# Cross attention: distance terms as two 64-row sides of TensorE's array, one PSUM bank per half of the queries

## The chip, the cores and the metric

The kernel runs on one core of one Trainium2 chip. The metric is the device time of one launch in microseconds (us), as the median of several runs. The profile is one execution, recorded by the hardware profiler.

## What is computed

There are 16 batches of 128 tokens by 128 features. The whole program is a cross attention with box distances, a quantised feed-forward network, an mLSTM layer and a mixture of experts. The change is in the first of these. Cut to what matters, in the reference:

```python
emb = box_relational_embedding(boxes)        # b, n, m, 8: sin and cos of 100*log distances
g = relu(einsum('bnmd,hd->bhnm', emb, Wg) + bg[None, :, None, None])
q = (queries @ Wq.T + bq).reshape(b, nq, 16, 64).transpose(0, 2, 1, 3)
k = (keys @ Wk.T + bk).reshape(b, nk, 16, 64).transpose(0, 2, 1, 3)
v = (values @ Wv.T + bv).reshape(b, nk, 16, 64).transpose(0, 2, 1, 3)
a = einsum('bhqd,bhkd->bhqk', q, k) / sqrt(64)
mn = softmax(log(clip(g, 1e-6, None)) + a, axis=-1)
out = einsum('bhqk,bhkd->bqhd', mn, v).reshape(b, nq, 1024) @ Wo.T + bo
```

## The kernel before

All 16 heads of a batch are worked on in four units of four heads (`UN` = 4, `HG` = 4). Units 0 and 1 are the even and odd heads of the first eight, units 2 and 3 those of the last eight; two such units are a pair. `over_batches` runs `slots(b, par, half)` for each batch, where `par` is the parity of the batch. Each engine has its own `slots`, which is its order of work written out by hand; nothing but semaphores ties the engines together. Work of two batches is interleaved: while batch b is in its scores, the last products of batch b-1 and the projections of b+1 are done.

On TensorE a batch is, in order: `scores(0)` (float32, 64 rows of contraction, with an identity product that subtracts the row maxima), `maxima(1)` (bf16, 64 rows), `geometry` of unit 0, `pv` of unit 2 of the batch before, both halves of `v_proj`, `geometry` 1, `pv` 3 of the batch before, `att_turn`, the first half of the next batch's q and k, `scores(1)`, `geometry` 2, `pv` 0, `att_turn`, the next batch's `maxima(0)`, `geometry` 3, `pv` 1, the second half of k and q, `out_proj`. `geometry` writes the distance terms of one unit for all 128 queries to `psG`. The number before the clip has two parts. A product with the tables `spin` and `spun` covers the terms that split into a query and a key factor (L900, 512 columns). Twelve products of 128 columns each (L903) cover the rest: the embedding lies with four groups `g` of 32 queries, so that its 128 rows are 4 kinds of terms times 32 queries, and `kron2` spreads a head's weights over 32 columns; three products per group give float16 halves their precision.

ScalarE takes the exponentials from `psS` (L1079, a pair in two instructions), the high float16 halves of the values (`v_hi`, L1033) and of the weighted probabilities (`gprob_hi`, L1045), `attT_out` (L1040), the bias of q (`q_out`, L1027), and shares of the next batches' embedding: squares, logarithms and copies in one parity, sines in the other, with table loads between. VectorE takes `neg_max` (L1134), `weigh` (L1141: maximum of `psG` and a floor, times `prob`), `normalise` (L1148, L1151: divides by the row sum), `v_lo` (L1162), `k_out` (L1158), `residual` (L1169) and its share of the embedding, among it `distance` (L1178, four instructions) and the range reduction (L1190, L1197). GpSimd makes the low halves (`low_gprob`, L824; `low_emb`, L818).

PSUM has eight banks: `psG`, `psV`, `psM` twice (maxima), `psS` twice (scores), and `aux` twice, which the projections, the transposes and the output product share. `prob`, `gprob` and `gprob2` hold two units each, so a unit's slot is taken again two units later.

Of the kernel before, what the change touches and what calls it, by code (L numbers as in the profile page):

```python
# [25 lines left out]
GN = P // NG  # L26
# [188 lines left out]
def prepare_phase(nc, T, sb, scope, x_sb, ctx_sb, ctxT2, ident, identb, bnst, mv, rstd, steps,  # L215
# [41 lines left out]
    wgk = sb("wgk", [H0, 4, GN], F32, scope)  # L257
# [55 lines left out]
    def half_of_kinds(a):  # L313

        return kinds[:, :, 2 * GN * a:2 * GN * a + 2 * GN].rearrange("p b (t n) -> p b t n", n=GN)

    def columns_of_places():

        return place[:, :, 0:2].unsqueeze(3).to_broadcast([P, B, 2, GN])
# [5 lines left out]
    with nc.Block() as block:  # L325
# [138 lines left out]
        def _(dve):  # L464
# [7 lines left out]
            v.tensor_copy(repeat[:].rearrange("p g (k n) -> p g k n", n=GN),  # L472
                          ident[:].rearrange("p (g n) -> p g n", n=GN).unsqueeze(2)
                          .to_broadcast([P, NG, NG, GN])).then_inc(repeat_ready, 1)
# [34 lines left out]
            for k in range(2):  # L509
                order.add(v.tensor_copy(wgk[:, 2 * k:2 * k + 2], wgh[:, 4 * k:4 * k + 2].unsqueeze(2)  # L510
                                        .to_broadcast([H0, 2, GN])))
# [5 lines left out]
            order.add(v.tensor_reduce(shift[:], ident[:, P // 2:], AX.X, ALU.add))  # L517
# [108 lines left out]
        def _(pe):  # L626
# [3 lines left out]
            pe.wait_ge(repeat_ready, 1)  # L630
# [23 lines left out]
            nc.tensor.transpose(wgp_psum, wgk[:].rearrange("h k n -> h (k n)"),  # L654
# [66 lines left out]
def attention_loop(nc, T, sb, scope, x_sb, ctxT2, identb, ident, bnst, mv, later, steps,  # L721
# [13 lines left out]
    prob = sb("prob", [P, 2, HG, P], F32, scope)  # L735
    gprob = sb("gprob", [P, 2, HG, P], F32, scope)
    gprob2 = sb("gprob2", [P, 2, 2, HG, P], F16, scope)
# [36 lines left out]
    def unit(a, u):  # L774

        return a[:, heads(u)[0]:heads(u)[-1] + 1:2]

# [10 lines left out]
    with nc.Block() as block:  # L788
# [18 lines left out]
        def _(pool):  # L807
# [13 lines left out]
            def low_gprob(b, u):  # L821
                pool.wait_ge(gphi_ready, UN * b + u + 1)
                gated()
                nc.gpsimd.tensor_tensor(gprob2[:, u % 2, 1], gprob[:, u % 2], gprob2[:, u % 2, 0],  # L824
                                        ALU.subtract).then_inc(gplo_ready, 1)
# [19 lines left out]
        def _(pe):  # L845
# [8 lines left out]
            def transposed_proj(k, src, b, half, into, done):  # L854

                for j in range(4):
                    c = 4 * half + j
                    for w_part, x_part in ((0, 0), (0, 1), (1, 0)):
                        mm = mm_(aux[into][:, j], wT2[:, k, w_part, c], src[:, x_part, b],  # L859
                                 start=(j == 0 and w_part + x_part == 0),  # L860
                                 stop=(j == 3 and w_part == 1), skip_group_check=True)
# [8 lines left out]
            def v_proj(b, half, into):  # L870
                for n, (x_part, w_part) in enumerate(((0, 0), (0, 1), (1, 0))):
                    mm = mm_(aux[into][:], ctxT2[:, x_part, b], wT2[:, 2, w_part, 4 * half:4 * half + 4],
# [3 lines left out]
            def maxima(par, pair):  # L876

                for j in range(HG):
                    for odd in range(2):
                        h = heads(2 * pair + odd)[j]  # L880
                        mm = mm_(psM[odd][:, j], upper(qT[rows_of(h), par, h // 2]),  # L881
# [17 lines left out]
            def geometry(b, par, half, u):  # L899
                mm_(psG[:], spin[:, b], unit(spun[:, half], u), start=True, stop=False, skip_group_check=True)  # L900
                for g in range(NG):
                    for e_part, w_part in ((0, 0), (0, 1), (1, 0)):
                        mm = mm_(psG[:, :, GN * g:GN * g + GN], emb2[:, par, e_part, g],  # L903
                                 unit(kron2[:, w_part], u), start=False,
                                 stop=(g == NG - 1 and e_part == 1), skip_group_check=True)
                mm.then_inc(geo_psum, 1)

            def pv(par, u):
                v = psV[:].rearrange("p a m -> p (a m)")
                for j, h in enumerate(heads(u)):  # L910
                    for p_part, v_part in ((0, 0), (0, 1), (1, 0)):
                        mm = mm_(v[:, j * (DK + 1):(j + 1) * (DK + 1)], gprob2[:, u % 2, p_part, j],  # L912
# [4 lines left out]
            def att_turn(par, half, into):  # L917
                for j in range(4):
                    c = 4 * half + j
                    mm = nc.tensor.transpose(aux[into][:, j], att[:, par, 2 * c:2 * c + 2], ident[:])  # L920
                mm.then_inc(attT_psum, 1)

            def out_part(bank, chunks):
                for c in chunks:
                    mm = mm_(bank[:, 0], attT[:, c], woT[:, c], start=(c == 0), stop=(c == CH - 1))  # L925
                return mm

            def out_proj(into):
                out_part(aux[into], range(CH)).then_inc(op_psum, 1)
# [12 lines left out]
            k_proj(0, 1, 1)  # L942
            maxima(0, 0)

            def slots(b, par, half):
# [7 lines left out]
                scores(par, 0)  # L953
                maxima(par, 1)
# [31 lines left out]
                if not first:  # L986
                    pe.wait_ge(att_ready, UN * b)
                    att_turn(nxt, 1, 1)
# [19 lines left out]
            att_turn((B - 1) % 2, 0, 1)  # L1008
# [3 lines left out]
            out_part(psM[0], range(0, CH // 2))  # L1012
            wait_pv(B - 1, 3)
            pv((B - 1) % 2, 3)
            pe.wait_ge(x1_ready, B - 1)
            pe.wait_ge(att_ready, UN * B)
            att_turn((B - 1) % 2, 1, 0)
            pe.wait_ge(attT_ready, 2 * B)
            out_part(psM[0], range(CH // 2, CH)).then_inc(op_psum, 1)

        @block.scalar
        def _(act):
            def q_out(b, par, half, frm):
                act.wait_ge(qp_psum, 2 * b + half + 1)
                for j in range(4):
                    c = 4 * half + j
                    ins = nc.scalar.activation(qT[:, par, c], aux[frm][:, j], ACT.Identity, bias=biasT[:, c:c + 1])  # L1027
                ins.then_inc(q_ready, 1)

            def v_hi(b, par, half):  # L1030
# [3 lines left out]
                               aux[half][:].rearrange("p a m -> p (a m)").rearrange("p (h e) -> p h e", e=DK)  # L1034
                               ).then_inc(vhi_ready, 1)

            def attT_out(b, half, frm):
                act.wait_ge(attT_psum, 2 * b + half + 1)
                after(act, op_psum, b)
                nc.scalar.copy(attT[:, 4 * half:4 * half + 4], aux[frm][:]).then_inc(attT_ready, 1)  # L1040

            def gprob_hi(b, u):
                act.wait_ge(gprob_ready, UN * b + u + 1)
                after(act, pv_psum, UN * b + u - 1)
                nc.scalar.copy(gprob2[:, u % 2, 0], gprob[:, u % 2]).then_inc(gphi_ready, 1)  # L1045
# [27 lines left out]
            q_out(0, 0, 0, 0)  # L1073
            q_out(0, 0, 1, 0)

            def exponentials(b, u):
                act.wait_ge(score_psum, UN * b + u + 1)
                after(act, gprob_ready, UN * b + u - 1)
                nc.scalar.activation(prob[:, u % 2], psS[u % 2][:], ACT.Exp,  # L1079
                                     scale=DK ** -0.5 / W_UP ** 2).then_inc(prob_ready, 1)  # L1080

            def slots(b, par, half):
# [11 lines left out]
                if not first:  # L1094
                    attT_out(b - 1, 0, 0)
                gprob_hi(b, 1)
                if not last:
                    q_out(b + 1, 1 - par, 0, 1)
# [1294 lines left out]
```

## Time and profile before

| | |
|---|---|
| Median of 3 runs | 563.91 us (563.46 to 566.45) |
| The profiled execution: span from first to last instruction | 563.5 us |
| PE (TensorE) busy | 457.3 us, 81% |
| DVE (VectorE) busy | 424.2 us, 75% |
| ACT (ScalarE) busy | 379.5 us, 67% |
| POOL (GpSimd) busy | 229.6 us, 41% |
| Attention loop, in the trace | from about 56.9 to 335 us |

In the rows below PE is TensorE's matmul, PEld its weight load, and PEclk the clock that was granted, as a share of full speed. Matmuls are pipelined: one that is recorded as 0.22 us long can be followed by the next after 0.06 us. The pace is read from the starts. In a timeline, neighbouring instructions of one kind are merged, with their count behind an x, and an idle time stands in brackets with what ended it.

### The profile page before, as it was taken

To read this page: it belongs to the slowest core of one execution; us is meant where nothing else is said; L and a number is where in the kernel's file an instruction comes from. 1 tells how busy PE (TensorE), PEld (TensorE's weight loads), DVE (VectorE), ACT (ScalarE), POOL (GpSimd) and SP (SyncE) were. 2 spreads that over 40 slices of the span, in tenths; PEclk is the share of its full clock that TensorE was granted. 3 is DMA by queue.
4 is the path that set the end of the run, shared out by engine and by line. 5 is a ranking of instruction groups with operands and counts; after the bars stand their busy time and mean duration, and the time that the engine had idled before them with its cause. 6 is when DMAs were issued, how large, how long until landed. Compare 5 with 4: busy or idle time off the path is not lost. (4 is left out here: it accounts for less than half of the span.)

```text
span 563.5 us, 15069 instructions
## 1 busy us (share of the span) xinstructions
PE 457.3 (81%) x5685; PEld 342.1 (61%) x5685; DVE 424.2 (75%) x1003; ACT 379.5 (67%) x704; POOL 229.6 (41%) x213
## 2 busy tenths in 40 slices
PE   6257789999999999999999967464497804999997
PEld 5245577887878888788887763143254503466665
DVE  7976768887787887877887759875389787866665
ACT  4575577787888878887787447865397713855453
POOL 3640444324242441423324214012699940366562
PEclk9558989999999999999999996575555555999999
DMA  9202400000000000000000006003200000000001
GB/s 224 82 0 69 99 2 2 2 3 0 0 0 0 0 2 2 1 0 0 0 0 1 2 2 100 14 2 86 41 2 2 3 0 1 1 1 20 20 1 39
DMA packets 19239, 11.67 MB, mean 21 GB/s; under 512 B 10064, under 2 KB 17128, under 8 KB 19192
## 3 DMA queue, kind: packets, MB, share of 16 engines
q1 hardware_dynamic: 18220, 10.07, 8.0%
q0 software_dynamic: 384, 0.60, 0.5%
q8 instruction: 30, 0.49, 0.4%
q10 hardware_dynamic: 588, 0.36, 0.2%
q14 instruction: 17, 0.14, 0.1%
HBM read 6.64 MB, written 1.05 MB: 14 GB/s over the span
## 5 line engine op out<-in xcount | busy, mean ns | idle before, releaser
L824 POOL TENSOR_TENSOR gprob<-gprob 128x512 f16<-128x512 f32 x64 | 74.8, 1169 | 139.5 <-ACT gprob L1045 139.4
L1141 DVE SCALAR_TENSOR_TENSOR gprob<-psG,prob 128x512 f32<-128x512 f32 x64 | 44.0, 687 | 19.5 <-ACT prob L1079 13.2
L1045 ACT CAST gprob<-gprob 128x512 f16<-128x512 f32 x64 | 39.6, 619 | 23.7 <-DVE gprob L1141 23.6
L903 PEld LDWEIGHTS psG<-kron,emb 128*128 128x128 f16 x768 | 48.7, 98 | 9.2
L903 PE MATMUL psG<-kron,emb 128*128 128x128 f16 x768 | 53.8, 220 | 0.0
L1134 DVE TENSOR_REDUCE negmax<-psM 128x4 bf16<-128x512 f32 x64 | 43.6, 682 | 11.6 <-PE psM L881 11.6
L2120 POOL TENSOR_TENSOR inter<-inter 128x512 f16<-128x512 f32 x30 | 34.7, 1159 | 23.7 <-ACT inter L2172 23.7
L1079 ACT ACTIVATE prob<-psS 128x512 f32<-128x512 f32 x64 | 34.6, 592 | 13.0 <-PE psS L895 12.9
L1027 ACT ACTIVATE qT<-aux,biasT 128x128 f32<-128x128 f32 x128 | 36.5, 368 | 8.0 <-PE aux L859 8.0
L891 PE MATMUL psS<-qT,kT 64*128 64x128 f32 x512 | 37.2, 284 | 5.7 <-ACT qT L1027 4.0
L2165 ACT ACTIVATE act_g<-psEG 128x512 f32<-128x512 f32 x32 | 19.1, 597 | 30.7 <-PE psEU L2287 30.2
L1857 POOL TENSOR_TENSOR cmat<-cmat 128x512 f16<-128x512 f32 x32 | 38.4, 1229 | 2.2 <-ACT cmat L1932 1.9
L2250 DVE TENSOR_TENSOR prod<-act_g,psEU 128x512 f32<-128x512 f32 x32 | 22.0, 687 | 22.7 <-ACT act_g L2165 22.6
L818 POOL TENSOR_TENSOR emb<-wave,emb 128x512 f16<-128x512 f32 x15 | 17.4, 1159 | 51.6 <-ACT emb L1071 51.6
L891 PEld LDWEIGHTS psS<-qT,kT 64*128 64x128 f32 x512 | 31.3, 187 | 9.7 <-issue 4.0
L912 PE MATMUL psV<-vx,gprob 128*128 128x65 f16 x768 | 34.2, 194 | 0.0
L1158 DVE TENSOR_TENSOR kT<-aux,biasT 128x512 f32<-128x512 f32 x32 | 22.0, 688 | 14.2 <-PE aux L859 14.2
L859 PE MATMUL aux<-xT,wT 128*128 (+1 forms) x384 | 28.6, 224 | 4.8 <-PEq L325 2.7
L1958 DVE SCALAR_TENSOR_TENSOR cmat<-psMS,decay 128x512 f32<-128x512 f32 x32 | 20.7, 684 | 15.5 <-ACT decay L1927 15.0
L925 PE MATMUL aux<-woT,attT 128*128 128x128 f32 x240 | 30.8, 281 | 1.6
L925 PEld LDWEIGHTS aux<-woT,attT 128*128 128x128 f32 x240 | 27.9, 191 | 4.0 <-DVE kT L1158 4.0
L1151 DVE TENSOR_TENSOR att<-psV,rsum 128x256 f32<-128x256 f32 x64 | 27.1, 424 | 3.9
(366 smaller groups left out, 1206.7 us busy)
## 6 DMA issues: line engine op xcount, KB each, us to landing
kS<-ctxT SPq DMA_DIRECT2D x24, 64.0 KB, 2.3
out_dram<-x_sb SPq DMA_DIRECT2D x4, 256.0 KB, 2.3
qS<-qT SPq DMA_DIRECT2D x12, 64.0 KB, 3.0
raw<-in_L_xattn_Wq_dram SPq DMA_DIRECT2D x1, 512.0 KB, 9.8
raw<-in_L_xattn_Wk_dram SPq DMA_DIRECT2D x1, 512.0 KB, 7.5
raw<-in_L_xattn_Wv_dram SPq DMA_DIRECT2D x1, 512.0 KB, 7.7
raw<-in_L_xattn_Wo_dram SPq DMA_DIRECT2D x1, 512.0 KB, 7.2
w<-in_L_ffn_w_dram SPq DMA_DIRECT2D x2, 256.0 KB, 2.8
```

The source lines that it names most:

```text
L824: nc.gpsimd.tensor_tensor(gprob2[:, u % 2, 1], gprob[:, u % 2], gprob2[:, u % 2, 0], ALU.subtract).then_inc(gplo_ready, 1)
L891: mm_(psS[odd][:, j], kT[rows_of(h), par, h // 2], qT[rows_of(h), par, h // 2], start=(j == 0), stop=False, skip_group_check=True)
L903: mm = mm_(psG[:, :, GN * g:GN * g + GN], emb2[:, par, e_part, g], unit(kron2[:, w_part], u), start=False, stop=(g == NG - 1 and e_part == ...
L912: mm = mm_(v[:, j * (DK + 1):(j + 1) * (DK + 1)], gprob2[:, u % 2, p_part, j], vx2[:, par, v_part, h], start=(j == 0 and p_part + v_part = ...
L925: mm = mm_(bank[:, 0], attT[:, c], woT[:, c], start=(c == 0), stop=(c == CH - 1))
L1027: ins = nc.scalar.activation(qT[:, par, c], aux[frm][:, j], ACT.Identity, bias=biasT[:, c:c + 1])
L1045: nc.scalar.copy(gprob2[:, u % 2, 0], gprob[:, u % 2]).then_inc(gphi_ready, 1)
L1079: nc.scalar.activation(prob[:, u % 2], psS[u % 2][:], ACT.Exp, scale=DK ** -0.5 / W_UP ** 2).then_inc(prob_ready, 1)
L1134: v.tensor_reduce(negmax[:, u % 2], psM[u % 2][:], AX.X, ALU.max, negate=True).then_inc(negmax_ready, 1)
L1141: v.scalar_tensor_tensor(out=flat(gprob[:, u % 2]), in0=flat(psG[:]), scalar=1e-6 * G_UP, in1=flat(prob[:, u % 2]), op0=ALU.max, op1=ALU.m ...
L1857: nc.gpsimd.tensor_tensor(cmat2[:, b % 3, 1, g], cmat[:, b % 2, g], cmat2[:, b % 3, 0, g], ALU.subtract).then_inc(clo_ready, 1)
L2120: nc.gpsimd.tensor_tensor(inter2[:, ring, 1], inter[:, ring], inter2[:, ring, 0], ALU.subtract).then_inc(lo_ready, 1)
```

## The change

`geometry` now works on a pair of units at once, eight heads. The queries are split into two halves of 64, called sides. Each side has a bank of its own, `psG[z]`, of eight heads by 64 queries. The rows of the embedding are arranged so that rows 0 to 63 belong to side 0 and rows 64 to 127 to side 1 (`repeat`, `shift`, `wgk` and `kron` are made accordingly, with `GN` = 16 queries a group instead of 32). The small products contract over 64 rows and alternate between the two sides. Their number per batch stays 48, of 128 columns each; that of the 512-column products stays four, each now for eight heads by 64 queries.

`weigh`, `gprob_hi` and `low_gprob` still run four times a batch, but each now takes eight heads by 64 queries. A `weigh` needs both exponentials of its pair, and a `pv` needs both low halves of its pair. `prob`, `gprob` and `gprob2` hold two pairs. The second bank of `psG` is paid for by the maxima: `psM` goes, `aux` has three banks, and the maxima are written to these, two of the three, between projections and transposes. The order of work on TensorE and VectorE is changed accordingly: geometry runs once behind `maxima(1)` and once behind `scores(1)`; both `neg_max` and both `weigh` of a pair stand next to each other.

```diff
-GN = P // NG
+SIDES = 2
+GN = P // (NG * SIDES)
+PAIR = 2 * HG
...
-    psG, psV = bank("psG"), bank("psV")
-    psM = [bank("psM0"), bank("psM1")]
+    psV = bank("psV")
+    psG = [scope.enter_context(nc.psum_tensor(f"psG{z}", [P, PAIR, P // SIDES], F32)) for z in range(SIDES)]
     psS = [bank("psS0"), bank("psS1")]
-    aux = [bank("aux0"), bank("aux1")]
+    aux = [bank("aux0"), bank("aux1"), bank("aux2")]
+    psM = [[aux[2], aux[0]], [aux[0], aux[1]]]
+    psO = aux[0][:, 0]
...
-            def geometry(b, par, half, u):
-                mm_(psG[:], spin[:, b], unit(spun[:, half], u), start=True, stop=False, skip_group_check=True)
+            def geometry(b, par, half, pair):
+                def of_pair(a):
+
+                    return a[:, PAIR * pair:PAIR * pair + PAIR].rearrange("p (j o) n -> p o j n", o=2)
+
+                for z in range(SIDES):
+                    mm_(psG[z][:], spin[:, b], side(of_pair(spun[:, half]), z), start=True, stop=False,
+                        skip_group_check=True)
                 for g in range(NG):
                     for e_part, w_part in ((0, 0), (0, 1), (1, 0)):
-                        mm = mm_(psG[:, :, GN * g:GN * g + GN], emb2[:, par, e_part, g],
-                                 unit(kron2[:, w_part], u), start=False,
-                                 stop=(g == NG - 1 and e_part == 1), skip_group_check=True)
-                mm.then_inc(geo_psum, 1)
+                        end = g == NG - 1 and e_part == 1
+                        for z in range(SIDES):
+                            rows = slice(z * P // SIDES, (z + 1) * P // SIDES)
+                            mm = mm_(psG[z][:, :, GN * g:GN * g + GN], emb2[rows, par, e_part, g],
+                                     of_pair(kron2[rows, w_part]), start=False, stop=end, skip_group_check=True)
+                            if end:
+                                mm.then_inc(geo_psum, 1)
...
-                pe.wait_ge(gplo_ready, UN * b + u + 1)
+                pe.wait_ge(gplo_ready, UN * b + 2 * (u // 2) + 2)
...
-            q_proj(0, 0, 0)
-            k_proj(0, 0, 1)
+            q_proj(0, 0, aux[2])
+            k_proj(0, 0, aux[0])
+            q_proj(0, 1, psS[0])
+            k_proj(0, 1, aux[1])
             pe.wait_ge(q_ready, 1)
-            q_proj(0, 1, 0)
             pe.wait_ge(k_ready, 1)
-            k_proj(0, 1, 1)
             maxima(0, 0)
...
                 scores(par, 0)
+                after(pe, x1_ready, b - 1)
                 maxima(par, 1)
...
-                after(pe, x1_ready, b - 1)
-                v_proj(b, 0, 0)
-                v_proj(b, 1, 1)
-                pe.wait_ge(gprob_ready, UN * b + 1)
-                geometry(b, par, half, 1)
+                v_proj(b, 0, aux[2])
+                pe.wait_ge(negmax_ready, UN * b + 3)
+                v_proj(b, 1, aux[0])
                 if not first:
                     wait_pv(b - 1, 3)
                     pv(nxt, 3)
+                    pe.wait_ge(negmax_ready, UN * b + 4)
+                    att_turn(nxt, 0, aux[1])
+                if not last:
                     pe.wait_ge(v_ready, 2 * b + 1)
-                    att_turn(nxt, 0, 0)
-                if not last:
+                    q_proj(b + 1, 0, aux[2])
                     pe.wait_ge(v_ready, 2 * b + 2)
-                    q_proj(b + 1, 0, 1)
-                    after(pe, attT_ready, 2 * b - 1)
-                    k_proj(b + 1, 0, 0)
+                    k_proj(b + 1, 0, aux[0])
...
                 pe.wait_ge(gprob_ready, UN * b + 2)
-                geometry(b, par, half, 2)
+                geometry(b, par, half, 1)
                 wait_pv(b, 0)
                 pv(par, 0)
+                if not first:
+                    pe.wait_ge(att_ready, UN * b)
+                    pe.wait_ge(attT_ready, 2 * b - 1)
+                    att_turn(nxt, 1, aux[1])
...
-                pe.wait_ge(gprob_ready, UN * b + 3)
-                geometry(b, par, half, 3)
                 wait_pv(b, 1)
                 pv(par, 1)
                 if not last:
-                    k_proj(b + 1, 1, 0)
                     after(pe, attT_ready, 2 * b)
-                    q_proj(b + 1, 1, 1)
+                    k_proj(b + 1, 1, aux[1])
+                    pe.wait_ge(negmax_ready, UN * (b + 1) + 1)
+                    q_proj(b + 1, 1, aux[2])
                 if not first:
                     if not last:
-                        pe.wait_ge(k_ready, 2 * (b + 1) + 2)
+                        pe.wait_ge(negmax_ready, UN * (b + 1) + 2)
                     pe.wait_ge(attT_ready, 2 * b)
-                    out_proj(0)
+                    out_proj()
...
             def weigh(b, u):
-                dve.wait_ge(prob_ready, UN * b + u + 1)
+                pair, z = divmod(u, SIDES)
+                dve.wait_ge(prob_ready, UN * b + 2 * pair + 2)
                 dve.wait_ge(geo_psum, UN * b + u + 1)
...
             def slots(b, par, half):
                 first, last = known(b, 0), known(b, B - 1)
                 neg_max(b, 2)
+                neg_max(b, 3)
                 weigh(b, 0)
+                weigh(b, 1)
                 if not first:
                     normalise(b - 1, 1 - par, 2)
-                neg_max(b, 3)
                 v_lo(b, par, 0)
                 v_lo(b, par, 1)
-                weigh(b, 1)
...
                 weigh(b, 2)
+                weigh(b, 3)
                 normalise(b, par, 0)
                 if not last:
                     neg_max(b + 1, 0)
-                weigh(b, 3)
-                if not last:
-                    k_out(b + 1, 1 - par, 1, 0)
                     neg_max(b + 1, 1)
+                    k_out(b + 1, 1 - par, 1)
```

## Rows read from the trace of the kernel before

**Rows 1.** The page, part 2: TensorE's busy tenths and granted clock, 40 slices.
```profile
PE   6257789999999999999999967464497804999997
...
PEclk9558989999999999999999996575555555999999
```

**Rows 2.** A window: PE, PEld, DVE, ACT, POOL busy us (instructions); clock; DMA.
```profile
180.00:200.00 20.00, 19.45 (x283) 15.88 (x282) 15.44 (x35) 16.95 (x32) 6.73 (x6) 1.00 0.00 0
```

**Rows 3.** Timeline of TensorE, batch from 178.35: start us, us, engine, line, operation.
```profile
178.35 1.16 PE L891 MATMUL psS<-qT,kT 64*128 64x128 f32 x16
179.44 0.62 PE L895 MATMUL psS<-identb,negmax 128*128 128x128 bf16 x8
180.00 0.41 PE L881 MATMUL psM<-kT,qT 64*128 64x128 bf16 x8
180.34 0.39 PE L900 MATMUL psG<-spun,spin 128*128 128x512 f16 x1
180.56 0.83 PE L903 MATMUL psG<-kron,emb 128*128 128x128 f16 x12
181.23 0.53 PE L912 MATMUL psV<-vx,gprob 128*128 128x65 f16 x12
181.60 1.46 PE L872 MATMUL aux<-wT,ctxT 128*128 128x512 f16 x6
...
186.55 1.16 PE L891 MATMUL psS<-qT,kT 64*128 64x128 f32 x16
187.65 0.62 PE L895 MATMUL psS<-identb,negmax 128*128 128x128 bf16 x8
188.11 0.38 PE L900 MATMUL psG<-spun,spin 128*128 128x512 f16 x1
...
195.57 0.68 PE L891 MATMUL psS<-qT,kT 64*128 64x128 f32 x7 [0.39 <-ACT qT L1027]
```

**Rows 4.** Timeline of TensorE, the batch before it.
```profile
161.60 1.16 PE L891 MATMUL psS<-qT,kT 64*128 64x128 f32 x16 [0.36 <-ACT qT L1027]
...
176.37 2.05 PE L925 MATMUL aux<-woT,attT 128*128 128x128 f32 x16
```

**Rows 5.** Timeline of ScalarE over the same stretch.
```profile
176.29 1.14 ACT L1027 ACTIVATE qT<-aux,biasT 128x128 f32<-128x128 f32 x4 [0.31 <-PE aux L859]
...
181.21 1.08 ACT L1079 ACTIVATE prob<-psS 128x512 f32<-128x512 f32 x2
...
190.69 0.58 ACT L1040 COPY attT<-aux 128x512 f32<-128x512 f32 x1
...
194.29 1.14 ACT L1027 ACTIVATE qT<-aux,biasT 128x128 f32<-128x128 f32 x4
...
197.26 1.09 ACT L1079 ACTIVATE prob<-psS 128x512 f32<-128x512 f32 x2
```

**Rows 6.** Timeline of VectorE, batch from 178.35.
```profile
181.84 0.69 DVE L1141 SCALAR_TENSOR_TENSOR gprob<-psG,prob 128x512 f32<-128x512 f32 x1 [0.71 <-ACT prob L1079]
182.45 0.17 DVE L1148 RECIPROCAL rsum<-psV 128x4 f32<-128x4 f32 x1
...
183.00 0.68 DVE L1134 TENSOR_REDUCE negmax<-psM 128x4 bf16<-128x512 f32 x1
...
188.84 0.69 DVE L1197 SCALAR_TENSOR_TENSOR whole<-whole,turns 128x512 f32<-128x512 f32 x1
```

**Rows 7.** Timeline of TensorE from 179.84 to 180.06, the first maxima.
```profile
180.00 0.23 PE L881 MATMUL psM<-kT,qT 64*128 64x128 bf16 x2
```

**Rows 8.** Timeline of VectorE, the batch before: its distances.
```profile
169.15 1.95 DVE L1178 TENSOR_SCALAR arg<-beta,alpha,gamma 128x128 f32 x4
```

**Rows 9.** Timeline of TensorE, scores of batch 0 and of batch 1.
```profile
56.88 0.38 PE L891 MATMUL psS<-qT,kT 64*128 64x128 f32 x2 [1.64 <-DVE negmax L1134]
...
75.73 0.38 PE L891 MATMUL psS<-qT,kT 64*128 64x128 f32 x2 [1.32 <-ACT qT L1027]
```

**Rows 10.** Busy time and granted clock in a window of batch 0.
```profile
71.00:72.00 1.00, 1.00 (x18) 1.00 (x16) 0.44 (x2) 0.00 (x0) 1.00 (x2) 0.50 0.00 0
```

More of the change, by code:

```diff
@@ L823, in low_gprob @@
                 gated()
-                nc.gpsimd.tensor_tensor(gprob2[:, u % 2, 1], gprob[:, u % 2], gprob2[:, u % 2, 0],
-                                        ALU.subtract).then_inc(gplo_ready, 1)
+                pair, z = divmod(u, SIDES)
+                nc.gpsimd.tensor_tensor(side(gprob2[:, pair, 1], z), side(gprob[:, pair], z),
+                                        side(gprob2[:, pair, 0], z), ALU.subtract).then_inc(gplo_ready, 1)
             def add_bias(t):
@@ L871, in v_proj @@
                 for n, (x_part, w_part) in enumerate(((0, 0), (0, 1), (1, 0))):
-                    mm = mm_(aux[into][:], ctxT2[:, x_part, b], wT2[:, 2, w_part, 4 * half:4 * half + 4],
+                    mm = mm_(into[:], ctxT2[:, x_part, b], wT2[:, 2, w_part, 4 * half:4 * half + 4],
                              start=(n == 0), stop=(n == 2))
@@ L876, in maxima @@
             def maxima(par, pair):
+                into = psM[pair]
                 for j in range(HG):
@@ L880, in maxima @@
                         h = heads(2 * pair + odd)[j]
-                        mm = mm_(psM[odd][:, j], upper(qT[rows_of(h), par, h // 2]),
+                        mm = mm_(into[odd][:, j], upper(qT[rows_of(h), par, h // 2]),
                                  upper(kT[rows_of(h), par, h // 2]), start=True, stop=True)
@@ L919, in att_turn, with out_part, out_proj @@
                     c = 4 * half + j
-                    mm = nc.tensor.transpose(aux[into][:, j], att[:, par, 2 * c:2 * c + 2], ident[:])
+                    mm = nc.tensor.transpose(into[:, j], att[:, par, 2 * c:2 * c + 2], ident[:])
                 mm.then_inc(attT_psum, 1)
-            def out_part(bank, chunks):
+            def out_part(into, chunks):
                 for c in chunks:
-                    mm = mm_(bank[:, 0], attT[:, c], woT[:, c], start=(c == 0), stop=(c == CH - 1))
+                    mm = mm_(into, attT[:, c], woT[:, c], start=(c == 0), stop=(c == CH - 1))
                 return mm
-            def out_proj(into):
-                out_part(aux[into], range(CH)).then_inc(op_psum, 1)
+            def out_proj():
+                out_part(psO, range(CH)).then_inc(op_psum, 1)
             def wait_pv(b, u):
                 pe.wait_ge(v_ready, 2 * b + u // 2 + 1)
-                pe.wait_ge(gplo_ready, UN * b + u + 1)
+                pe.wait_ge(gplo_ready, UN * b + 2 * (u // 2) + 2)
                 after(pe, att_ready, UN * b + u)
-            q_proj(0, 0, 0)
-            k_proj(0, 0, 1)
+            q_proj(0, 0, aux[2])
+            k_proj(0, 0, aux[0])
+            q_proj(0, 1, psS[0])
+            k_proj(0, 1, aux[1])
             pe.wait_ge(q_ready, 1)
-            q_proj(0, 1, 0)
             pe.wait_ge(k_ready, 1)
-            k_proj(0, 1, 1)
             maxima(0, 0)
@@ L1033, in v_hi @@
                 nc.scalar.copy(vx2[:, par, 0, 8 * half:8 * half + 8, 0:DK],
-                               aux[half][:].rearrange("p a m -> p (a m)").rearrange("p (h e) -> p h e", e=DK)
+                               aux[0 if half else 2][:].rearrange("p a m -> p (a m)").rearrange("p (h e) -> p h e", e=DK)
                                ).then_inc(vhi_ready, 1)
@@ L1039, in attT_out @@
                 after(act, op_psum, b)
-                nc.scalar.copy(attT[:, 4 * half:4 * half + 4], aux[frm][:]).then_inc(attT_ready, 1)
+                nc.scalar.copy(attT[:, 4 * half:4 * half + 4], frm[:]).then_inc(attT_ready, 1)
             def gprob_hi(b, u):
+                pair, z = divmod(u, SIDES)
                 act.wait_ge(gprob_ready, UN * b + u + 1)
-                after(act, pv_psum, UN * b + u - 1)
-                nc.scalar.copy(gprob2[:, u % 2, 0], gprob[:, u % 2]).then_inc(gphi_ready, 1)
+                after(act, pv_psum, UN * (b - 1) + 2 * pair + 2)
+                nc.scalar.copy(side(gprob2[:, pair, 0], z), side(gprob[:, pair], z)).then_inc(gphi_ready, 1)
             def square(g, par):
@@ L1162, in v_lo, with residual @@
                 v.tensor_tensor(vx2[:, par, 1, 8 * half:8 * half + 8, 0:DK],
-                                aux[half][:].rearrange("p a m -> p (a m)").rearrange("p (h e) -> p h e", e=DK),
+                                aux[0 if half else 2][:].rearrange("p a m -> p (a m)").rearrange("p (h e) -> p h e", e=DK),
                                 vx2[:, par, 0, 8 * half:8 * half + 8, 0:DK], ALU.subtract).then_inc(v_ready, 1)
-            def residual(b, bank=aux[0]):
+            def residual(b, frm=psO):
                 dve.wait_ge(op_psum, b + 1)
                 dve.wait_ge(x_biased, 4)
-                v.tensor_tensor(x_sb[:, b], x_sb[:, b], bank[:, 0], ALU.add).then_inc(x1_ready, 1)
+                v.tensor_tensor(x_sb[:, b], x_sb[:, b], frm, ALU.add).then_inc(x1_ready, 1)
                 dve.wait_ge(x1_ready, b + 1)
@@ L1199, in fraction @@
                                        op1=ALU.subtract).then_inc(frac_ready, 1)
-            k_out(0, 0, 0, 1)
-            k_out(0, 0, 1, 1)
+            k_out(0, 0, 0)
+            k_out(0, 0, 1)
             neg_max(0, 0)
@@ L1222, in slots @@
                 if not last:
-                    k_out(b + 1, 1 - par, 0, 0)
+                    k_out(b + 1, 1 - par, 0)
                 if par == 1 and made(b + 1):
@@ L1256, in _ @@
             aggregate(v, steps["dve"].on(dve), mv, bnst, range(B - 1))
-            residual(B - 1, psM[0])
+            residual(B - 1, aux[2][:, 0])
 def quantise_weights(nc, dve, order, later, stage):
```

87 lines of the change are left out of this document (44 added, 43 removed).

## The prediction

> **What bounds the kernel now.** I first read the page's slices: TensorE is busy at nine tenths or more, at full clock, through nearly all of the attention loop, slices 7 to 23 [rows 1]. A 20 us window confirms it: TensorE 19.45 us, VectorE 15.4, ScalarE 17.0, GpSimd 6.7 [rows 2]. So the loop looks TensorE-bound. Everything after about 335 us is untouched by the change, so the sum is made over the loop (56.9 to 335 us) alone.
>
> Then I read the timeline of one odd batch in order of starts [rows 3]. It runs from the scores product at 178.35 to the next one at 195.57: 17.22 us. The even batch before it began at 161.60 [rows 4], so it took 16.75; a pair of batches takes 33.97 us. Only one named idle time stands inside: 0.39 us for ScalarE's qT before the next scores [rows 3]. But the engines that feed TensorE are little behind it. ScalarE reaches the exponentials of the odd batch only at 181.21, 2.86 us after the scores began, since the even batch ends with qT at 176.29, a table load, two logarithms and another table load [rows 5]. At the end of the odd batch it goes attT at 190.69, a table load, sine, emb, gprob, qT at 194.29 and then releases the scores of the next batch [rows 5]. VectorE's order is fixed too [rows 6]. The question is what happens when TensorE gets shorter and these two chains don't.
>
> **What TensorE saves.** Before, a unit of four heads costs one 512-column product, 0.22 us from its start to the next, and twelve products of 128 columns, 0.67 us [rows 3]: 0.056 each. Four units: 3.56 us a batch. After, the number of 512-column products stays at four (0.88 us). The 48 small ones become 24 pairs of 64-row products in the two row halves. The trace has this form in the maxima: two products stand at 0.23 us, eight at 0.41 [rows 7, 3], so each further pair costs 0.06 us (0.058 by the starts), hardly more than one full product. Twelve pairs are 0.70 us. Going over between 128-row and 64-row work has a price as well: the eight identity products take 0.46 us up to 128-row work (187.65 to 188.11) and 0.56 up to the maxima (179.44 to 180.00), so 0.1 us to go in; the maxima's 0.34 for four pairs leaves 0.1 us to come out [rows 3]. Geometry of a pair of units is then 0.44 + 0.70 + 0.2 = 1.33 us, two a batch 2.67. Saved: 3.56 - 2.67 = 0.89 us a batch, 14.2 us over 16 batches, if nothing else were late.
>
> **What the new order costs.** The geometry product of units 1 and 3 was also filler. In the old order weigh(0) is followed by normalise of the last batch's unit 2, while TensorE does the values and then geometry 1; only then does it need normalise 2 for pv(3). In the new one neg_max(3) and weigh(1) stand before that normalise, weigh(0) waits for both exponentials, and geometry 1 is gone from in between. All times below count from the start of the batch's scores.
>
> Odd batch. TensorE: scores and identity 1.65, maxima 1.99, geometry 3.31, pv(2) 3.68 (0.37, from 181.23 to 181.60 [rows 3]), values 4.97 (each half three products of 512 columns, 0.65). VectorE: exponentials from 2.86 to 3.94, weigh(0) 4.0, weigh(1) 4.6, normalise(2) 5.2, done 5.9, with 0.61 for a weigh and 0.55 to 0.7 for a normalise [rows 6]. So pv(3) starts at about 5.95, a stall of 1.0 us. Where ScalarE's tail of the even batch comes 0.2 to 0.3 later (below), it is 6.25. The transposes and the two projections follow, and scores(1) begins at 8.35 to 8.65; before it was 186.55 - 178.35 = 8.20 [rows 3]. The first half saves nothing.
>
> Second half: identity done at 10.2, geometry 11.5. weigh(2) needs that and VectorE's 2.2 us of range reduction (before it ended with 188.84 + 0.6, at 11.1 [rows 6]; now behind k_out at 9.4, at 11.6): 11.65. weigh(3) 12.25, normalise(0) 12.85, done 13.5, and pv(1) waits for it: TensorE is ready at 12.8, a stall of 0.8. On ScalarE: gprob 12.35, attT 12.9 (before 12.34), then the same table load, sine, emb, gprob and qT as in [rows 5], which take 4.9 us from the start of attT to the scores: 17.77. The odd batch goes from 17.22 to 17.77, +0.55.
>
> Even batch. Here the exponentials come at 1.7 (197.26 against 195.57 [rows 3, 5]) to 2.8, so weigh(0) waits for the geometry, 3.45; weigh(1) 4.05, normalise(2) 4.66 to 5.4, pv(3) 5.45: a stall of 0.5. scores(1) at 7.85, 0.3 earlier than before. That is lost again: ScalarE must square the distances, VectorE takes 1.95 us for them after normalise(3), as it did from 169.15 [rows 8], now from 7.45 against 7.55. Exponentials at 10.05 as before, both needed: weigh(2) 11.15, weigh(3) 11.75, normalise(0) 12.36, done 13.05. TensorE was ready for pv(1) at 11.98: 1.1 us of stall. The projections, 1.34, and the output product, 1.98 (176.37 to 178.35 [rows 3, 4]), bring the scores to 16.79, against 16.75. ScalarE's tail is 0.3 later.
>
> What is hidden: the prologue of VectorE has one copy more, early, and GpSimd's kron work halves, both ahead of long waits, so 0; if uncovered under 1 us. The weigh, hi and lo operations keep their number and size (64-column runs instead of whole tiles); I take 0, with 5% of VectorE's 0.69 (0.03 x 64 = 2 us) as the upper bound. The maxima now wait for the residual two batches back; it comes about 0.9 us into the batch and is needed at 1.65, so 0. The shared banks delay nothing either: each neg_max ends 0.5 us or more before its bank is rewritten.
>
> **The sum.** Seven odd batches (1 to 13) at +0.55: +3.9. Seven even ones (2 to 14) at +0.04: +0.3. Start: the four projections no longer wait for q and k, -0.3, and batch 0, which now runs from 56.88 to 75.73 [rows 9], hangs on VectorE's distances; afterwards its second weigh follows the first at once, -0.9. Last batch and drain: the 1.0 us stall at pv(1) isn't covered by anything, +1.0. Together +4.0 us. The profiled execution spans 563.5 us, 0.4 under the median of 563.91, so 567.5 and, as a median, 567.9. The 14 us saved on TensorE turn into waits at two places a batch.
>
> **The rivals.**
> 1. The saving survives (faster). TensorE remains the bound, and the stalls at pv(3) and pv(1) stay under about 0.4 us a batch together. For it: 19.45 of 20 us busy [rows 2]. Against: normalise sits behind two weighs in both places. It decides where exponentials or distances come 1 us earlier than I place them. 14.2 less what small stalls take, some 3: about 552 us.
> 2. Even. Errors of 0.3 us a batch in my walk through the order cancel the 4 us: 561 to 566.5. Nothing speaks against it but the signs of my terms.
> 3. The clock falls. In batch 0, after TensorE had waited for VectorE, the granted clock was 0.50 in the window from 71 us [rows 10], the lower level of 1.2 GHz. With 1.6 to 1.9 us of stall a batch the same can happen in the loop. A product of 128 columns then takes twice its 0.056 us; some 30 products in such a stretch make about 1.5 us, and six to ten falls 577 to 583. Against: the old loop, whose odd batches wait 0.39 us [rows 3], shows nine tenths or more in every slice from the seventh to the twenty-third [rows 1].
> 4. The halves don't overlap (the change doesn't do what it says): the weight loads stay 48 a batch, and if they take turns, a pair costs 0.112, geometry 0.65 us more per pair of units, 1.3 a batch, of which stalls hide half: +10 on my sum, 578. Against: the maxima's pitch [rows 7]. A moving operand in runs of 16 elements instead of 32 is the part that no row shows; between 0.058 and 0.112 I take the near row. The Trainium skill has the rule behind this rival ("TensorE: Matmul & The Clock Gate", "LDWEIGHTS (loading the stationary operand)"): a load's time goes by its columns, and fewer rows don't shorten it. By that rule the 48 loads keep their old price and this change saves nothing on them; the trace bears it out for one load and not for the pace, since the maxima pass two loads in 0.058 us [rows 7].
>
> **Chances.** Forecast (566 to 572) 0.42, rival 1 0.20, rival 2 0.23, rival 3 0.10, rival 4 0.05. About 0.5% (2.8 us) is what a measurement tells from no change. Faster: rival 1 and a quarter of rival 2, 0.26. Same: the rest of rival 2 and a quarter of the forecast, 0.28. Slower: 0.46. The bounds of the unknown costs are -3 (walk) to +2 (strides) around 568. To leave out no more than 2 in 10 the range goes from 554, into rival 1, to 575; the forecast's own is 564 to 572.
>
> **What would show it.** Right: geometry of a pair of units at 1.3 us between its first 512-column product and what follows; pv(3) and pv(1) idle before, released by VectorE's att; TensorE's busy share in 160 to 300 us down from 97% to about 91%; odd batches at 17.8, even at 16.8 us. Wrong: a pair of batches under 33.2 us, or a clock under 1.00 between 90 and 320 us, or small products at 0.1 us a pair.

## The result and the profile after

The changed kernel takes 571.1 us (568.5 to 573.1, 4 runs) against 563.9 us: ratio 1.0104, 95% interval 1.0079 to 1.0128. It is about 1% slower, 7.2 us in the medians. The forecast was 567.9 us, with 554 to 575 as its range and a chance of 0.46 for slower. The profiled execution spans 570.0 us, 6.5 more than the one before.

First the page of the changed kernel, part 2 (it answers to [rows 1]), then its busy time in the window of [rows 2], with the same columns.

```profile
PE   6366688988989898989989876555497804999997
...
PEclk9657979999999999999999895575555555899999
```

```profile
180.00:200.00 20.00, 17.45 (x276) 13.93 (x276) 14.71 (x35) 17.57 (x33) 5.74 (x5) 1.00 0.00 0
```

TensorE's busy time has fallen from 19.45 to 17.45 us in 20, at full clock. The work has become shorter and the time hasn't: the rest is waiting. The timeline of TensorE in one odd batch shows where. It answers to [rows 3].

```profile
179.91 1.16 PE L904 MATMUL psS<-qT,kT 64*128 64x128 f32 x16
181.01 0.62 PE L908 MATMUL psS<-identb,negmax 128*128 128x128 bf16 x8
181.56 0.40 PE L894 MATMUL aux<-kT,qT 64*128 64x128 bf16 x8
181.90 0.60 PE L918 MATMUL psG<-spun,spin 128*128 128x512 f16 x2
182.43 0.84 PE L925 MATMUL psG<-kron,emb 64*128 64x128 f16 x24
183.21 0.54 PE L934 MATMUL psV<-vx,gprob 128*128 128x65 f16 x12
183.59 1.46 PE L884 MATMUL aux<-wT,ctxT 128*128 128x512 f16 x6
186.19 0.53 PE L934 MATMUL psV<-vx,gprob 128*128 128x65 f16 x12 [1.15 <-DVE att L1172]
...
188.46 1.16 PE L904 MATMUL psS<-qT,kT 64*128 64x128 f32 x16
...
192.25 0.40 PE L894 MATMUL aux<-kT,qT 64*128 64x128 bf16 x8
193.72 0.53 PE L934 MATMUL psV<-vx,gprob 128*128 128x65 f16 x12 [1.06 <-DVE att L1172]
...
195.42 2.00 PE L947 MATMUL aux<-woT,attT 128*128 128x128 f32 x16
197.76 0.49 PE L904 MATMUL psS<-qT,kT 64*128 64x128 f32 x4 [0.34 <-ACT qT L1047]
```

The geometry of a pair of units runs from 181.90 to 183.21: 1.31 us. The two big products take 0.53 with the passage from 128-row to 64-row work, the 24 small ones 0.78 with the passage back. Before, the same eight heads took 1.77. But both pv products wait for `att`, which VectorE's `normalise` writes, 1.15 and 1.06 us. VectorE in the same batch (answers to [rows 6]):

```profile
184.21 1.29 DVE L1163 SCALAR_TENSOR_TENSOR gprob<-psG,prob 128x512 f32<-128x512 f32 x2 [0.92 <-ACT prob L1100]
185.41 0.17 DVE L1169 RECIPROCAL rsum<-psV 128x4 f32<-128x4 f32 x1
185.62 0.42 DVE L1172 TENSOR_TENSOR att<-psV,rsum 128x256 f32<-128x256 f32 x1
...
191.04 0.69 DVE L1218 SCALAR_TENSOR_TENSOR whole<-whole,turns 128x512 f32<-128x512 f32 x1
191.65 1.28 DVE L1163 SCALAR_TENSOR_TENSOR gprob<-psG,prob 128x512 f32<-128x512 f32 x2
192.85 0.17 DVE L1169 RECIPROCAL rsum<-psV 128x4 f32<-128x4 f32 x1
193.14 0.42 DVE L1172 TENSOR_TENSOR att<-psV,rsum 128x256 f32<-128x256 f32 x1
```

Both times it is two weighs (x2), then the normalise, and 0.15 us after its end the pv. The first pair waits for ScalarE's exponentials, which an odd batch gets late (183.09, 3.18 us after the scores; 2.86 before, [rows 5]):

```profile
179.34 1.28 ACT L1074 ACT_TABLE_LOAD   x1
180.63 1.15 ACT L1074 ACTIVATE arg<-arg 128x512 f32<-128x512 f32 x2
181.80 1.28 ACT L1138 ACT_TABLE_LOAD   x1
183.09 1.09 ACT L1100 ACTIVATE prob<-psS 128x512 f32<-128x512 f32 x2
```

By the starts of the scores the whole loop divides as follows. Odd and even are means over batches 2 to 13; "last" is batch 15 with the drain, up to the first product of the next stage. All are us; the parts are of one profiled execution each, the last column is the median of all runs. Batch 14 is left out of the table: it went from 16.48 to 16.34 with the change.

| kernel | batch 0 | batch 1 | even | odd | last | median us |
|---|---|---|---|---|---|---|
| before | 18.85 | 18.00 | 16.73 | 17.22 | 21.56 | 563.9 |
| changed | 19.04 | 19.13 | 16.56 | 17.89 | 24.07 | 571.1 |
| e1 | 18.08 | 19.56 | 16.19 | 17.67 | 21.50 | 563.2 |
| e2 | 19.20 | 18.50 | 16.56 | 17.18 | 22.55 | 564.8 |
| e3 | 18.20 | 18.49 | 16.19 | 16.67 | 21.50 | 556.4 |
| e4 | 21.57 | 19.58 | 17.02 | 18.06 | 22.54 | 576.0 |
| e5 | 18.98 | 16.65 | 16.95 | 16.71 | 21.57 | 563.3 |
| e6 | 20.99 | 18.95 | 16.74 | 17.13 | 21.63 | 566.0 |
| e7 | 18.84 | 18.32 | 16.12 | 17.90 | 22.10 | 564.8 |
| e8 | 17.03 | 17.48 | 17.05 | 16.16 | 21.50 | 556.5 |

The loop's start moved about as well, from 53.7 to 57.0 us over these ten executions, with nothing changed ahead of it in the experiments. A difference of 1 us there says nothing. Batches 0 and 1 are uncertain too, since the granted clock fell in one of them in all ten executions, for a shorter or longer time.

The clock at the two ends of the loop matters for reading this table. Windows of the changed kernel, then of the one before; the third figure from the end is the granted clock:

```profile
75.00:80.00 5.00, 4.78 (x58) 3.71 (x58) 2.53 (x5) 4.87 (x7) 0.57 (x1) 0.63 0.00 0
...
325.00:330.00 5.00, 5.00 (x66) 4.02 (x64) 1.10 (x3) 2.19 (x4) 1.40 (x2) 0.71 0.01 3
```

```profile
75.00:80.00 5.00, 4.27 (x62) 3.31 (x63) 2.47 (x6) 4.94 (x9) 0.57 (x1) 1.00 0.00 0
...
325.00:330.00 5.00, 4.64 (x62) 4.34 (x62) 3.09 (x10) 3.59 (x5) 2.32 (x2) 1.00 0.00 0
```

A value between 0.50 and 1.00 means that a part of the window ran at 1.2 GHz and the rest at 2.4. In batch 0 the clock fell in both kernels [rows 10]. In the kernel before it was back at full by 75 us, ahead of the scores of batch 1; in the changed kernel it wasn't. In batch 15 it fell in the changed kernel alone, of the ten kernels in the table. Its TensorE had waited for VectorE ahead of both falls:

```profile
71.14 0.53 PE L934 MATMUL psV<-vx,gprob 128*128 128x65 f16 x12 [2.50 <-DVE att L1172]
...
75.22 2.08 PE L904 MATMUL psS<-qT,kT 64*128 64x128 f32 x16 [1.32 <-ACT qT L1047]
77.23 1.03 PE L908 MATMUL psS<-identb,negmax 128*128 128x128 bf16 x8
...
324.54 0.82 PE L934 MATMUL psV<-vx,gprob 128*128 128x65 f16 x12 [1.61 <-DVE att L1172]
325.17 1.10 PE L942 MATMUL aux<-ident,att 128*128 128x128 f32 x4
326.20 1.96 PE L904 MATMUL psS<-qT,kT 64*128 64x128 f32 x16
```

In the kernel before, the product that answers to the first line:

```profile
71.38 0.87 PE L912 MATMUL psV<-vx,gprob 128*128 128x65 f16 x12
```

In the changed kernel the scores of batch 1 took 2.0 us up to the identity products, and one of the two scores of batch 15 1.9, instead of 1.09. In e2, described below, batch 15 has the same order of work and the same wait, and the clock stayed:

```profile
319.79 0.53 PE L934 MATMUL psV<-vx,gprob 128*128 128x65 f16 x12 [1.61 <-DVE att L1176]
320.16 0.63 PE L942 MATMUL aux<-ident,att 128*128 128x128 f32 x4
320.72 1.16 PE L904 MATMUL psS<-qT,kT 64*128 64x128 f32 x16
```

There the last part of the loop takes 22.55 us, in the changed kernel 24.07. In e4, too, the wait there was 1.6 us, and the clock stayed. So in that profiled execution the last part is 2.5 us longer than before by 1.5 us of clock and 1.0 us of waiting. In how many of the changed kernel's runs the clock fell there is not known, since one was profiled.

### The profile page after: what moved, and what is told of

Read it like the earlier page. It is cut to its first block and busy times, and to the rows that moved or that the text cites. A ratio compares the mean times of both kernels' runs of the same rounds, so it can differ in the third digit from the quotient of the medians.

```text
span 570.0 us, 15088 instructions
## 1 busy us (share of the span) xinstructions
PE 442.8 (78%) x5685; PEld 319.5 (56%) x5685; DVE 424.1 (74%) x1004; ACT 378.3 (66%) x704; POOL 228.8 (40%) x213
## 5 line engine op out<-in xcount | busy, mean ns | idle before, releaser
L1163 DVE SCALAR_TENSOR_TENSOR gprob<-psG,prob 128x512 f32<-128x512 f32 x64 | 41.2, 685 | 19.0 <-ACT prob L1100 14.0
L934 PEld LDWEIGHTS psV<-vx,gprob 128*128 128x128 f16 x768 | 27.5, 98 | 42.4 <-issue 27.4
L1155 DVE TENSOR_REDUCE negmax<-aux 128x4 bf16<-128x512 f32 x64 | 41.1, 683 | 12.8 <-PE aux L894 12.8
L904 PE MATMUL psS<-qT,kT 64*128 64x128 f32 x512 | 38.9, 293 | 5.2 <-ACT qT L1047 3.8
L904 PEld LDWEIGHTS psS<-qT,kT 64*128 64x128 f32 x512 | 32.9, 196 | 9.6 <-issue 5.5
L947 PE MATMUL aux<-woT,attT 128*128 128x128 f32 x256 | 32.4, 279 | 1.0 <-ACT attT L1060 1.0
L947 PEld LDWEIGHTS aux<-woT,attT 128*128 128x128 f32 x256 | 29.9, 192 | 1.3 <-ACT attT L1060 1.3
L2307 PE MATMUL psEG<-xTe,moe_w 128*128 128x512 f16 x108 | 30.5, 393 | 0.0
L2307 PE MATMUL psEU<-xTe,moe_w 128*128 128x512 f16 x108 | 30.5, 392 | 0.0
```

What stands on the lines that cost most here:

```text
L904: mm_(psS[odd][:, j], kT[rows_of(h), par, h // 2], qT[rows_of(h), par, h // 2], start=(j == 0), stop=False, skip_group_check=True)
L947: mm = mm_(into, attT[:, c], woT[:, c], start=(c == 0), stop=(c == CH - 1))
L1155: v.tensor_reduce(negmax[:, u % 2], psM[u // 2][u % 2][:], AX.X, ALU.max, negate=True).then_inc(negmax_ready, 1)
L1163: v.scalar_tensor_tensor(out=side(gprob[:, pair], z), in0=psG[z][:], scalar=1e-6 * G_UP, in1=side(prob[:, pair], z), op0=ALU.max, op1=ALU. ...
L2307: mm = mm_(banks[bank][:], w2[:, kind, w_part, e], xT2[:, x_part, TG * t:TG * t + TG], start=(w_part + x_part == 0), stop=(w_part == 1))
```

## The experiments

All ratios are to the kernel before, which ran beside them on the same chip, one chip for e1 to e4 and another for e5 to e8, with medians of 564.9 and 564.7 us. Between the two groups the ratios are to be compared.

**e1: normalise back between the weighs.**

```diff
                 weigh(b, 0)
-                weigh(b, 1)
                 if not first:
                     normalise(b - 1, 1 - par, 2)
+                weigh(b, 1)
...
                 weigh(b, 2)
-                weigh(b, 3)
                 normalise(b, par, 0)
+                weigh(b, 3)
```

> The changed kernel, with VectorE's normalise moved back between the two weighs at both places (weigh 0, normalise 2, weigh 1; weigh 2, normalise 0, weigh 3). Theory: the time is lost because each normalise stands behind two weighs. Then pv(3) and pv(1) start 0.6 us earlier; the even batch gains 0.6 us, the odd one 0.35 (the first projection then waits for v_lo), about 0.95 a pair of 34.4, in all some 6 us: 564 to 566 us. Rival, ScalarE's table loads set the pace: the normalise only fills idle time, 569 to 572. Rival, the price lies in the shared banks or in going between 64 and 128 rows: no change either, 569 to 572.

Measured: 563.2 us, ratio 0.9961 (0.9946 to 0.9976). That is a little under the expected 564 to 566. Moving two normalises, with no operation added or taken away, gives back the whole loss and a little more. Both rivals fall: waits that come from banks or from the passage between 64 and 128 rows would have stayed. In the table even batches gain 0.37 us and odd ones 0.22, less than the 0.6 and 0.35 expected. These two alone are 3.5 us over batches 2 to 13, more than the 3.0 that the change had cost there. The last batch with the drain gains 2.6, but 1.5 of it is the clock, which didn't fall there in e1.

**e2: two table loads early.**

```diff
                 exponentials(b, 3)
+                if par == 1 and made(b + 1):
+                    nc.scalar.preload_act_table(ACT.Sin)
                 gprob_hi(b, 2)
...
                 gprob_hi(b, 3)
+                if par == 0 and made(b + 2):
+                    nc.scalar.preload_act_table(ACT.Ln)
                 if not last:
                     q_out(b + 1, 1 - par, 1, aux[2])
```

> The changed kernel, with two of ScalarE's table loads asked for earlier, in its idle time: the sine table before the high half of unit 2 in odd batches, the logarithm table before the q bias in even ones. No other order is changed. Theory of the walk: the exponentials of odd batches come 1.3 us earlier, pv(3) there 0.85, and the next scores no longer wait for qT (0.4): the odd batch goes from 17.85 to about 16.6 us, the even one stays at 16.5, some 9 us in all: about 562. Rival, normalise alone sets the pace: 569 to 572.

Measured: 564.8 us, ratio 0.9996 (0.9976 to 1.0015). The odd batch goes from 17.89 to 17.18, not to 16.6. Its first half came out as said (scores(1) at 7.79 instead of 8.55 us). In the second the wait for qT went, but pv(1) then waited 1.6 us for VectorE's `att`, so the time came out at 564.8 and not at the expected 562. One wait had hidden the other.

**e3: both edits.**

> Both edits together: normalise between the weighs and the two table loads early. If both waits are on the path in turn, a pair of batches takes 31.8 to 32.3 us instead of 34.4, in all 552 to 557 us, which would be faster than the kernel before the change. If they are the same wait seen twice, no better than the better of the two alone, about 562.

Measured: 556.4 us, ratio 0.9835 (0.9811 to 0.9860). The time lies in the expected range; a pair of batches takes 32.9 us, where 31.8 to 32.3 was said. From the ratios (1.0104, 0.9961, 0.9996, 0.9835) the two edits give 1.4% and 1.1% alone and 2.7% together, which within the intervals is their sum: two chains, each on the path. In the odd batches, where both act, they give 0.22 and 0.71 us alone and 1.22 together. TensorE in an odd batch of e3:

```profile
179.23 1.46 PE L884 MATMUL aux<-wT,ctxT 128*128 128x512 f16 x6
180.52 0.53 PE L934 MATMUL psV<-vx,gprob 128*128 128x65 f16 x12
...
187.18 0.41 PE L894 MATMUL aux<-kT,qT 64*128 64x128 bf16 x8
188.50 0.53 PE L934 MATMUL psV<-vx,gprob 128*128 128x65 f16 x12 [0.92 <-DVE att L1176]
```

The wait at pv(3) is gone; the one at pv(1) remains.

**e4: the sides in turn.** Only the order of the small products changes; both sides still use 64 rows and two banks.

```diff
-                for g in range(NG):
-                    for e_part, w_part in ((0, 0), (0, 1), (1, 0)):
-                        end = g == NG - 1 and e_part == 1
-                        for z in range(SIDES):
+                for z in range(SIDES):
+                    for g in range(NG):
+                        for e_part, w_part in ((0, 0), (0, 1), (1, 0)):
+                            end = g == NG - 1 and e_part == 1
```

> The changed kernel with the loops of the geometry product turned about: the twelve small products of side 0 first, then the twelve of side 1, so that two row halves never work at once; all counts, banks and waits stay. Theory: a pair of units costs 24 x 0.056 instead of 12 x 0.058, 0.65 us more; half of that falls into the stalls, +1.7 us a pair of batches, 580 to 586 us. Rival, TensorE is no longer on the path: within 2 us of the changed kernel. Rival, the halves never overlapped: within 1 us, and the small products already at 0.056 each.

Measured: 576.0 us, ratio 1.0191 (1.0160 to 1.0222), 0.9% or 5 us over the changed kernel. The geometry of e4:

```profile
186.44 1.31 PE L925 MATMUL psG<-kron,emb 64*128 64x128 f16 x24
187.68 0.54 PE L934 MATMUL psV<-vx,gprob 128*128 128x65 f16 x12
```

The 24 products take 1.24 us instead of 0.78, so alternation is what makes most of the overlap. Of 0.92 us more work a batch, an even batch shows 0.46 and an odd one 0.17: TensorE's time is still partly on the path, and most of it falls into the stalls. The expected 0.65 us a pair of units was too much by 0.19, and with it the forecast of 580 to 586. The edit didn't stop the overlap altogether: by their starts the products follow each other every 0.056 us, but the last four of side 0 and the first four of side 1 stand together between 186.90 and 187.08, as pairs.

**e5: the kernel before with the table loads early.**

> The kernel before the change, with the same two table loads asked for earlier and nothing else. If the gain of the edited new kernel over the old one (556.4 against 564.9 us) comes from the table loads alone, the old kernel reaches about 558 here. By the walk, its odd batch loses the 0.4 us wait for qT and its even one gets 0.2 us for a later qT: 562 to 564.5 us. Then the 64-row form is worth the rest.

Measured: 563.3 us, ratio 0.9966 (0.9950 to 0.9982). Odd batches fall from 17.22 to 16.71, even ones rise from 16.73 to 16.95. So of e3's 1.65% the table loads account for 0.3% in the old form. The rest goes with the 64-row form and its overlap, which the next run bears out.

**e6: e3 with the sides in turn.**

> The kernel with normalise between the weighs and the table loads early, but with side 0's twelve small products ahead of side 1's. The geometry of a pair of units should take 0.46 us more, as measured in the run of the changed kernel with this edit. If waits still hide part, +0.3 to +0.6 us a batch, 561 to 566; if TensorE is the bound now, the full 0.9 us a batch, 571; if it is off the path, 557.

Measured: 566.0 us, ratio 1.0001 (0.9976 to 1.0026). The geometry of a pair of units, from 173.49 to 175.26, takes 1.77 us, what the same eight heads took before the change:

```profile
173.49 0.59 PE L918 MATMUL psG<-spun,spin 128*128 128x512 f16 x2
174.02 1.31 PE L925 MATMUL psG<-kron,emb 64*128 64x128 f16 x24
175.26 0.54 PE L934 MATMUL psV<-vx,gprob 128*128 128x65 f16 x12
```

So without TensorE's saving e3 is no faster than the kernel before. The same edit as in e4 now costs 1.7% instead of 0.9. A batch grows by 0.55 (even) and 0.46 us (odd) of the 0.92, together 1.01 where e4 showed 0.63: once the other waits were less, the overlap of the halves was worth more. The remainder of the 1.7% is mostly batch 0, where the clock was down longer.

**e7: only the second of e1's two moves.**

> The changed kernel with normalise 0 between weigh 2 and weigh 3; normalise 2 stays behind both weighs. Of the 8 us that both places gave, this place is said to give the larger part: even batches 16.2 instead of 16.55 us, odd ones unchanged at 17.85 (ScalarE's sine chain ends them), and the last batch and drain 2.5 us less: 565 to 567 us. Rival, the first place gives the gain: 570 to 571.

Measured: 564.8 us, ratio 1.0007 (0.9984 to 1.0030). This place gives the even batches their 0.4 us, and odd ones nothing, as said. The last batch gains 2.0, of which 1.5 is the clock again. The first place gives what is left to e1, 0.2 us in odd batches.

**e8: less ahead of the second half.** To e3's edits, two moves:

```diff
                     whole_cycles(b + 1, 0)
                     fraction(b + 1, 0)
-                    whole_cycles(b + 2, 1)
-                    fraction(b + 2, 1)
...
                     k_out(b + 1, 1 - par, 1)
+                if par == 1 and made(b + 1):
+                    whole_cycles(b + 2, 1)
+                    fraction(b + 2, 1)
...
                     square(b + 2, 0)
-                    square(b + 3, 1)
                 exponentials(b, 2)
                 exponentials(b, 3)
+                if par == 0 and made(b + 2):
+                    square(b + 3, 1)
```

> Normalise between the weighs, the table loads early, and two pieces of embedding work taken out from ahead of the second half: VectorE's second range reduction of odd batches goes behind k_out, ScalarE's second square of even batches behind the exponentials. If the remaining stalls at pv(1), 1.1 us in both batches, are made by these, odd batches take 16.0 and even ones 15.7 us, 548 to 552 in all. If DVE or ScalarE is simply full, the work comes back at the end of the batch and the time stays at 555 to 557.

Measured: 556.5 us, ratio 0.9846 (0.9820 to 0.9872), the same as e3. The odd batch fell by 0.51 us and the even one rose by 0.86: the moved work came back at the head of the next batch, where ScalarE waits for it.

```profile
190.94 0.63 ACT L1086 ACTIVATE wave<-whole 128x512 f32<-128x512 f32 x1 [1.65 <-DVE whole L1223]
191.59 1.28 ACT L1146 ACT_TABLE_LOAD   x1
192.88 1.09 ACT L1100 ACTIVATE prob<-psS 128x512 f32<-128x512 f32 x2
```

The expected 548 to 552 was missed. How the gain in the odd batch could be kept without the loss in the even one stayed open.

## Why the prediction was right, point by point

The direction, the mechanism and the range came out. The size was too small: 4.0 us forecast, 7.2 measured in the medians and 6.5 in the profiled execution. The two ends of the loop make up the difference.

- **TensorE's saving.** 1.33 us for the geometry of a pair of units was said, 1.31 measured. The pace of a pair of products, 0.058 in the maxima [rows 7], held here too, runs of 16 elements and all. Rival 4 fell. TensorE's busy share in 160 to 300 us fell to 89% (124.6 of 140 us), where 91% was said.
- **Odd batches.** 17.77 was said, 17.85 measured from 179.91 to 197.76. The parts hold as well: scores(1) at 8.65 said and 8.55 measured; a stall at pv(3) of 1.3 us both; scores waiting for qT. The stall at pv(1) was sized at 0.8 and is about 1.1.
- **Even batches.** 16.79 was said, 16.56 measured. The order of waits is as said. The exponentials of the second half came at 9.82 us instead of 10.05. This term was too large by 0.2 us a batch.
- **That the order of VectorE costs it.** Shown by e1: the move of two normalises returned all of the loss. That ScalarE's late exponentials and its sine chain are a second cause was shown by e2 and e3.
- **What failed: the terms for the two ends.** Without the start these three were to add 0.65 us (-0.9, +0.55, +1.0) and added 3.8. The twelve steady batches (2 to 13) were to add 3.5 and added 3.0; that this is so close is in part luck, since the even ones came out 1.3 us below the forecast in all and the odd ones 0.7 above.
  - Batch 0 was to gain 0.9 and lost 0.2. The second weigh of its second pair does stand right behind the first. But the first waits for both exponentials and `normalise` stands behind both, so pv(1), which the next projections stand behind on TensorE, starts 14.96 us into the batch (71.14) instead of 14.50 (71.38). The prediction left this out, though it had the same step in the other batches.
  - Batch 1 was to lose 0.55 and lost 1.1. Its scores ran at the lower clock, 2.0 us instead of 1.09. The same odd batch lost 0.3 in e7 (18.32 against 18.00), where the clock was back before it began.
  - The last batch and drain were to lose 1.0 and lost 2.5: 1.0 by the wait, as e2 shows (22.55 against 21.56), and 1.5 by the clock. This is rival 3 at a place where the prediction didn't put it. In the steady part, 80 to 320 us, the clock stayed at 1.00 with 2 us of waiting a batch. In this batch VectorE's weight quantisation stands ahead of `neg_max`, as it did before the change, and there alone a bank shared with the maxima showed: the second v product waited 0.29 us for it.
  - The start was to gain 0.3 and gained 0.7, but it moves by more than that between executions, so this proves nothing.
- **Luck.** The clock is in no term of the sum, and in the profiled execution it made up 1.5 us in the last batch alone. That the time still lies within the range is owed to its width, not to the terms of the ends.
- **Rivals 1 and 2.** The saving did not survive, and the errors of the walk were not large enough to cancel the loss. e3 shows what rival 1 needed: with the waits shortened the same product form gives a kernel of 556 us.

## What to carry to other kernels

When a product is made shorter, look at what it was covering. Here each geometry product gave VectorE the time to normalise, and merging them into one took that away at two places a batch. An engine that is busy 97% can still be pressed closely by two others: list for each of its waits how late the releaser comes, and move the release ahead of work that nobody waits for yet. Where two such chains meet in one stage, shorten both before judging: in the odd batches here the repairs gave 0.22 and 0.71 us alone and 1.22 together. A profile of one execution can also hold a fall of the clock that another doesn't have, so compare a stage over several kernels before giving its time to the change.

## What the hardware showed

- 64-row products in alternating halves pass at 0.058 us a pair, weight loads included, where one full 128-row product takes 0.056. With one side's twelve ahead of the other's the 24 took 1.24 us with the passage back. One by one they pass at 0.056 too, as a full product does; four of each side ran as pairs where the two sides meet.
- Each passage between 128-row and 64-row work cost close to 0.1 us: the last small pair starts 0.15 us ahead of the next product, where 0.056 is usual. The Trainium skill says in "TensorEngine Tiling (Array Packing)", "Tiling Modes", that tiles in different rows load and multiply in parallel, and that going over to another mode drains the engine. The trace agrees on the first with a pair at 0.058 us; of the second it shows the price, 0.1 us a passage.
- In the changed kernel the clock stayed at full for 240 us with two waits of TensorE of 0.5 to 1.2 us in nearly every batch. It fell in batches 0 and 15, after waits of 2.5 and 1.6 us. The same wait of 1.6 us in batch 15 brought no fall in e2 and e4, so the length of the last wait alone doesn't decide it.
- The same four instructions of VectorE's range reduction occupied it for 2.5 us in the changed kernel and 3.0 us in e2, where GpSimd's subtraction stood fully beside the first. The first of the four took 1.27 us there, 0.77 in the changed kernel, where the subtraction lay beside a part of it, and the third, which is the same operation with GpSimd idle, 0.42 in both. Whether the two contend was not tried.
